# The head of a DLRM tower made by halves of the batch in the ring of bank pairs, its first layer's first half ahead of the last row sums, lone pairs first

**Trace summary.** One profiled execution on the slowest core, in us unless ns is written; L12 is line 12 of the kernel. 1 busy time (PEld: TensorE's weight loads), 2 busy tenths in 40 slices (PEclk: granted clock), 3 DMA queues, 4 the chain that ended last, 5 costly groups with the idle time before them and its releaser, 6 DMA issues.

```text
span 466.2 us, 7691 instructions
## 1 busy us (share of the span) xinstructions
PE 431.8 (93%) x3296; PEld 222.8 (48%) x3296; DVE 302.7 (65%) x284; ACT 33.9 (7%) x53; POOL 241.9 (52%) x260
## 2 busy tenths in 40 slices
PE   0878997799999999999989999999999999989996
PEld 0545665467667677676533333333333333324442
DVE  0046767288878787888658788878798787860000
ACT  1120000000010000000100000000100000000222
POOL 5777777777447777777777777777400000000000
PEclk9999999799999999999989999999999999989999
DMA  7433344245434444445313232322211100000000
GB/s 258 122 70 101 101 110 120 49 111 127 119 91 119 118 118 118 116 120 125 90 48 96 69 75 71 74 71 74 63 45 47 45 1 0 1 0 0 1 0 0
DMA packets 24051, 35.94 MB, mean 77 GB/s; under 512 B 6321, under 2 KB 7089, under 8 KB 24018
## 3 DMA queue, kind: packets, MB, share of 16 engines
q1 hardware_dynamic: 15826, 27.05, 19.9%
q0 software_dynamic: 8192, 8.40, 9.4%
HBM read 35.43 MB, written 0.00 MB: 76 GB/s over the span
## 4 chain that ended last, share of the span: by engine, by line
PE 79%; POOL 12%; issue 5%; DMA 2%; DVE 2%; ACT 1%; ACTq 0%; DVEq 0%
PE banks L550 44%; PE row_sums L514 23%; POOL gathered L335 12%; PE banks L570 5%; PE banks L578 3%; PE banks L493 3%; DMA gathered<-in_tbl,ids_sb 2%; PE row_sums L570 1%; DVE products L431 1%; DVE products L437 1%; DMA ids_sb<-in_ids 0%; DVE products L439 0%; ACT fields L374 0%; ACT fields L385 0%; PE banks L585 0%
## 5 line engine op out<-in xcount | busy, mean ns | idle before, releaser
L335 POOL DMA_INDIRECT gathered<-in_tbl,ids_sb x256 | 241.7, 944 | 90.5 <-issue 74.7
L550 PE MATMUL banks<-fields,kernels 64*128 64x256 f32 (+1 forms) x1536 | 243.4, 460 | 1.9 <-DVE products L431 1.1
L550 PEld LDWEIGHTS banks<-fields,kernels 64*128 64x128 f32 x1536 | 140.7, 187 | 103.1 <-DVE products L425 41.8
L431 DVE TENSOR_TENSOR products<-banks,fields 128x1024 f32<-128x1024 f32 x116 | 134.6, 1216 | 52.7 <-PE banks L550 52.7
L425 DVE TENSOR_TENSOR products<-banks,fields 128x1024 f32<-128x1024 f32 (+1 forms) x128 | 144.3, 1184 | 33.5 <-PE banks L550 33.4
L514 PE MATMUL row_sums<-products,selector 128*32 128x256 f32 (+1 forms) x1488 | 122.5, 462 | 2.1 <-DVE products L439 2.1
L514 PEld LDWEIGHTS row_sums<-products,selector 128*32 128x32 f32 x1488 | 42.4, 111 | 67.5 <-issue 33.2
L493 PE MATMUL banks<-identity_sb,gathered 128*128 128x128 f32 x128 | 20.2, 287 | 25.8 <-DMA gathered<-in_tbl,ids_sb 24.7
L350 ACT ACTIVATE fields<-banks 128x1024 f32<-128x1024 f32 (+1 forms) x25 | 17.7, 717 | 252.0 <-PE banks L493 252.0
L493 PEld LDWEIGHTS banks<-identity_sb,gathered 128*128 128x128 f32 x128 | 13.8, 142 | 37.4 <-issue 14.6
L570 PE MATMUL banks<-sums,w_head 128*128 128x512 f32 x48 | 22.3, 614 | 0.0
(11 more groups left out here) (19 smaller groups left out, 23.1 us busy)
## 6 DMA issues: line engine op xcount, KB each, us to landing
kernels<-in_kernel_stream SPq DMA_DIRECT2D x96, 256.0 KB, 2.7
gathered<-in_tbl,ids_sb POOLq DMA_INDIRECT x256
fields<-in_w_top SPq DMA_DIRECT2D x1, 512.0 KB, 3.7
fields<-in_w_rows SPq DMA_DIRECT2D x1, 512.0 KB, 4.6
w_top_sb<-in_w_top SPq DMA_DIRECT2D x1, 512.0 KB
ids_sb<-in_ids SPq DMA_DIRECT2D x1, 128.0 KB, 2.2
identity_sb<-in_identity SPq DMA_DIRECT2D x1, 64.0 KB, 4.3
sums<-in_dense_t SPq DMA_DIRECT2D x4, 16.0 KB
```

The lines of the kernel that those rows point to most:

```text
L335: nc.gpsimd.indirect_dma_start(gathered[:, slot, t, EMB * odd:EMB * (odd + 1)], None, tables[field], bass.IndirectOffsetOnAxis(ap=ids_sb[: ...
L431: nc.vector.tensor_tensor(made.rearrange("p (u c) w -> p u c w", c=2), inner[:, :, :, :], second.to_broadcast([P, 2, 2, width]), ALU.mult) ...
L550: last = matmul(bank_pair(FILL_OF_STEP[k])[:, chunk, width * i:width * (i + 1)], kernels[rows, load % KERNEL_SLOTS, at:at + P], fields[row ...
```

**Timings so far.**

- median of 3 runs: 469.27 us (467.57 to 469.39)
- profiled execution, its own time: 468.04 us
- its span in the trace: 466.2 us
- PE busy: 431.8 us (93%)
- DVE busy: 302.7 us (65%)
- ACT busy: 33.9 us (7%)
- chain that ended last: PE 79%, POOL 12%, issue 5%
- mean granted TensorE clock: 0.983

**Task.**

```python
pij = jnp.einsum('bpe,dpe,bpd->bp', p, kernel, q)   # 496 field pairs
z = pij @ W.T + b                                   # 256 columns
h = jnp.concatenate([z, dense_ctx], axis=1)         # 272 columns
h = jnp.maximum(h @ W_top1 + b_top1, 0.0)           # 512
h = jnp.maximum(h @ W_top2 + b_top2, 0.0)           # 256
y = h @ W_top3                                      # 1
```

**Modification.** The order of tile pairs puts each group of four lone pairs ahead of the full pairs of the same field couple, so the last steps are full ones. The head's layers become fills of the ring of three bank pairs, by halves of the batch. The two parts of h1 for the first half (which needs only pieces one and two) are issued between the last step and the row sums that follow it; then come h2 of the first half, h1 of the second, y of the first, h2 of the second and y of the second. ScalarE copies the first half's y and SyncE stores it by itself; the second half's first h2 tile is activated as soon as its matmuls are done, and ScalarE and VectorE copy two parts each of the second half's y. The diff leaves out the declarations of semaphores.

```diff
@@ -25,10 +25,10 @@
 
 TILE_PAIRS = []
 for _at, _m in enumerate(PAIR_ORDER):
-    TILE_PAIRS += [[("full", _m, _n)] for _n in PAIR_ORDER[:_at]]
     if _at % 4 == 3:
         _a, _b, _c, _d = PAIR_ORDER[_at - 3:_at + 1]
         TILE_PAIRS.append([("lone", _c, _d), ("lone", _a, _b)])
+    TILE_PAIRS += [[("full", _m, _n)] for _n in PAIR_ORDER[:_at]]
 GROUPS = len(TILE_PAIRS) // 2
 UNITS, GROUP_UNITS = [], []
 for _g in range(GROUPS):
@@ -148,6 +148,18 @@
     for _take in TAKES_BEFORE_SUMS.get(_k, []):
         FILL_OF_TAKE[_take] = len(FILLS)
         FILLS.append(("take", _take))
+
+
+HEAD_FILLS = [("h1", 0, 0), ("h1", 0, 1), ("h2", 0, 0), ("h1", 1, 0), ("h1", 1, 1), ("y", 0, 0), ("h2", 1, 0),
+              ("y", 1, 0)]
+FILL_OF_HEAD = {}
+for _layer in HEAD_FILLS:
+    FILL_OF_HEAD[_layer] = len(FILLS)
+    FILLS.append(("head", _layer))
+
+
+
+HEAD_COPIED = {layer: sum(name != "y" for name, _, _ in HEAD_FILLS[:k + 1]) for k, layer in enumerate(HEAD_FILLS)}
 
 
 def fills_of_kind(kind, k):
...
@@ -243,15 +253,15 @@
         def flat_bank_pair(k):
             return bank_pair(k).rearrange("p a b -> p (a b)")
 
-        def h1_banks(half):
-            pairs = (banks[0], banks[1]) if half == 0 else (banks[2], row_sums)
-            return [pair[:, i, :] for pair in pairs for i in range(2)]
-
-        def h2_banks(half):
-            return [banks[half][:, 0, :], banks[half][:, 1, :]]
-
-        def y_part(quarter):
-            return banks[2][32 * quarter:32 * quarter + 1, 0, 0:BATCH // 4]
+        def half_columns(half):
+            return slice(HALF * half, HALF * (half + 1))
+
+        def y_part(half, quarter):
+            return bank_pair(FILL_OF_HEAD["y", half, 0])[32 * quarter:32 * quarter + 1, 0, 0:P]
+
+        def y_columns(half, quarter):
+            first = HALF * half + P * quarter
+            return slice(first, first + P)
 
         def columns_of(piece):
             first, width = PIECES[piece]
@@ -315,9 +325,12 @@
 
                 sp.wait_ge(filled, FILL_OF_STEP[last_step_of_load(load - KERNEL_SLOTS)] + 1)
                 load_kernels(load)
-            sp.wait_ge(y_ready, 1)
-            sp.dma_start(out.rearrange("b o -> o b"), y_row).then_inc(y_stored, 16)
-            sp.wait_ge(y_stored, 16)
+            stored = out.rearrange("b o -> o b")
+            sp.wait_ge(first_y_ready, 1)
+            sp.dma_start(stored[:, half_columns(0)], y_row[:, half_columns(0)]).then_inc(y_stored, 16)
+            sp.wait_ge(last_y_ready, 2)
+            sp.dma_start(stored[:, half_columns(1)], y_row[:, half_columns(1)]).then_inc(y_stored, 16)
+            sp.wait_ge(y_stored, 32)
 
         @block.gpsimd
         def _(pool):
@@ -368,23 +381,40 @@
                     if BATCHES[b][1][-1] % POSITIONS == POSITIONS - 1:
                         copy_sums(b)
 
-            def relu_tiles(dst, banks_of, made, made_count, bias, ready, tiles, half):
-                act.wait_ge(made, made_count)
-                for t in range(tiles):
-                    last = nc.scalar.activation(dst[:, t, HALF * half:HALF * (half + 1)], banks_of[t],
-                                                ACT.Relu, bias=bias[:, t:t + 1])
-                last.then_inc(ready, 1)
+            def relu_h1(half, part):
+                layer = ("h1", half, part)
+                act.wait_ge(filled, FILL_OF_HEAD[layer] + 1)
+                for i in range(2):
+                    t = 2 * part + i
+                    last = nc.scalar.activation(h1[:, t, half_columns(half)], bank_pair(FILL_OF_HEAD[layer])[:, i, :],
+                                                ACT.Relu, bias=b_head[:, t:t + 1])
+                last.then_inc(head_copied, 1)
+
+            def relu_h2(t, half):
+                return nc.scalar.activation(h2[:, t, half_columns(half)],
+                                            bank_pair(FILL_OF_HEAD["h2", half, 0])[:, t, :],
+                                            ACT.Relu, bias=b_top2_sb[:, t:t + 1])
 
             act.wait_ge(head_bias_ready, 1)
-            for half in range(HALVES):
-                relu_tiles(h1, h1_banks(half), h1_made, half + 1, b_head, h1_ready, H1_TILES, half)
-            for half in range(HALVES):
-                relu_tiles(h2, h2_banks(half), h2_made, half + 1, b_top2_sb, h2_ready, H2_TILES, half)
-            act.wait_ge(y_made, 1)
+            relu_h1(0, 0)
+            relu_h1(0, 1)
+            act.wait_ge(filled, FILL_OF_HEAD["h2", 0, 0] + 1)
+            relu_h2(0, 0)
+            relu_h2(1, 0).then_inc(head_copied, 1)
+            relu_h1(1, 0)
+            relu_h1(1, 1)
+            act.wait_ge(filled, FILL_OF_HEAD["y", 0, 0] + 1)
             for quarter in range(4):
-                last = nc.scalar.activation(y_row[:, BATCH // 4 * quarter:BATCH // 4 * (quarter + 1)],
-                                            y_part(quarter), ACT.Copy)
-            last.then_inc(y_ready, 1)
+                last = nc.scalar.activation(y_row[:, y_columns(0, quarter)], y_part(0, quarter), ACT.Copy)
+            last.then_inc(first_y_ready, 1)
+            act.wait_ge(first_h2_made, 1)
+            relu_h2(0, 1)
+            act.wait_ge(filled, FILL_OF_HEAD["h2", 1, 0] + 1)
+            relu_h2(1, 1).then_inc(head_copied, 1)
+            act.wait_ge(filled, FILL_OF_HEAD["y", 1, 0] + 1)
+            for quarter in range(2):
+                last = nc.scalar.activation(y_row[:, y_columns(1, quarter)], y_part(1, quarter), ACT.Copy)
+            last.then_inc(last_y_ready, 1)
 
         @block.vector
         def _(dve):
@@ -443,6 +473,11 @@
                     if BATCHES[b][1][-1] == GROUPS - 1:
                         add_last_sums(b)
 
+            dve.wait_ge(filled, FILL_OF_HEAD["y", 1, 0] + 1)
+            for quarter in range(2, 4):
+                last = nc.vector.tensor_copy(y_row[:, y_columns(1, quarter)], y_part(1, quarter))
+            last.then_inc(last_y_ready, 1)
+
         @block.tensor
         def _(pe):
             matmul = nc.tensor.matmul
@@ -457,8 +492,12 @@
                     pe.wait_ge(product_ready, fills_of_kind("step", before))
                 elif kind == "take":
                     pe.wait_ge(take_copied, fills_of_kind("take", before))
+                elif kind == "weights":
+                    pe.wait_ge(head_weights_ready, fills_of_kind("weights", before))
+                elif FILLS[before][1][0] == "y":
+                    pe.wait_ge(first_y_ready, 1)
                 else:
-                    pe.wait_ge(head_weights_ready, fills_of_kind("weights", before))
+                    pe.wait_ge(head_copied, HEAD_COPIED[FILLS[before][1]])
 
             def make_head_bias():
                 pe.wait_ge(head_inputs_loaded, 16 * 4)
@@ -523,6 +562,44 @@
             make_head_weights(1, 2)
             pe.wait_ge(selector_ready, 1)
             pe.wait_ge(head_bias_ready, 1)
+
+            def make_h1(half, part):
+                fill = FILL_OF_HEAD["h1", half, part]
+                wait_bank_pair(fill)
+
+                pieces = sum(first < HALF * (half + 1) for first, _ in PIECES)
+                pe.wait_ge(sums_copied, (ROW_TILES - 1) * pieces)
+                pe.wait_ge(last_sums_added, pieces)
+                for tile in range(ROW_TILES):
+                    for i in range(2):
+                        t = 2 * part + i
+                        last = matmul(bank_pair(fill)[:, i, :], w_head[:, tile, P * t:P * (t + 1)],
+                                      sums[:, tile, half_columns(half)], start=tile == 0, stop=tile == ROW_TILES - 1)
+                last.then_inc(filled, 1)
+
+            def make_h2(half):
+                fill = FILL_OF_HEAD["h2", half, 0]
+                wait_bank_pair(fill)
+                for parts in range(2):
+                    pe.wait_ge(head_copied, HEAD_COPIED["h1", half, parts])
+                    for t in range(H2_TILES):
+                        for part in range(2 * parts, 2 * parts + 2):
+                            last = matmul(bank_pair(fill)[:, t, :], w_top2_sb[:, part, P * t:P * (t + 1)],
+                                          h1[:, part, half_columns(half)], start=part == 0, stop=part == H1_TILES - 1)
+                        if half == 1 and t == 0 and parts == 1:
+                            last.then_inc(first_h2_made, 1)
+                last.then_inc(filled, 1)
+
+            def make_y(half):
+                fill = FILL_OF_HEAD["y", half, 0]
+                wait_bank_pair(fill)
+                pe.wait_ge(head_copied, HEAD_COPIED["h2", half, 0])
+                for part in range(H2_TILES):
+                    for quarter in range(4):
+                        last = matmul(y_part(half, quarter), w_top3_sb[:, part:part + 1],
+                                      h2[:, part, y_columns(half, quarter)],
+                                      start=part == 0, stop=part == H2_TILES - 1, tile_position=(0, 32 * quarter))
+                last.then_inc(filled, 1)
 
             takes_here = 0
```

(44 more changed lines are left out.)

**Effect.** The edit saved 1.7% of the run time.

The changed kernel took 460.86 us, median of five runs (459.14 to 461.07), against 469.21 us (467.57 to 469.39) for the kernel before: a ratio of 0.9833, 95% interval 0.9807 to 0.9860. The forecast of 463.8 us went the right way, but was about 3 us too high, and the median lies 0.4 us under the lower end of the range (461.3 us); the gain is 8.35 us where 5.3 us had been added up.

What follows compares the result with a forecast made beforehand. TensorE was taken to set the pace from the last row sums to the second layer's end, then a chain through ScalarE and the store. Terms: 2.1 + 1.8 + 2.0 - 0.6 = 5.3 us; forecast 463.8 us, range 461.3 to 466.6.

Steps and rivals of the forecast that it cites:

- The gap ahead of the last row sums: TensorE's 2.13 us idle before the last sums should vanish, filled by some 13.8 us of the first half's first layer.
- The lower clock behind that gap: In the last sums and first layer, the granted clock falls to 0.66; about 1.8 us return if no gap starts it.
- The tail by halves: After the second layer, only one activation, half the last layer and two copies per engine follow, saving 2.0 us.
- the extra last layer: The first half's last layer, now inside TensorE's stream, should cost about 0.6 us.
- moving the lone pairs should shift the gather-bound start by under 1 us either way: At the kernel's start, where PE and VectorE wait for gathers and takes, the new order changes under 1 us.

**Why the prediction went the right way and stopped 3 us short.**

The kernel became faster by 8.35 us (469.21 to 460.86 us). The forecast had added up 5.3 us, all of it in the head, the three layers that follow the last step. (From 469.27 us that gives 464.0 us; the 463.8 us forecast lie 0.2 us under their own sum.) The larger part did come from there: from the end of the steps to the end of the span the profile before has 52.76 us and the profile after 47.90 us, so 4.86 us, and with the head's part of the change alone the kernel took 463.76 us against 468.32 us.

The rest lies ahead of the head, where the forecast had nothing: in the two profiles the steps end at 413.39 us and at 409.27 us, 4.12 us apart. About 2.6 us of that are the new order's, since with the order alone the steps ended at 410.81 us. About 1.5 us differ between executions: in the four profiles of kernels with the new order and the take where that order puts it, the steps end at 409.27, 410.81, 411.03 and 412.07 us.

What the order changes for the better is the place of one take, that is, of TensorE's transposes of gathered fields, which empty the buffers that GpSimd gathers into. The first take of the second piece moves from behind step 65 to behind step 62. GpSimd, which stopped there for 10.32 us, stops for 4.00 to 6.79 us in those four profiles, and a wait of TensorE for a gather near 232 us goes, with the stretch of lower clock behind it. Moving that one take in the otherwise unchanged kernel before made it 463.28 us against 468.32 us and ended the steps 3.72 us earlier; moving it back in the kernel after made it 465.76 us against 461.94 us and ended them 3.86 us later. The other moves of the order cost some of it, about 1.1 us by the ends of the steps (3.72 against 2.6 us). With the order alone TensorE waits 0.83 us for a gather near 270 us, which it doesn't with the one take moved; the remainder stays open.

**The gap ahead of the last row sums, put at 2.1 us: right.** TensorE waited 2.13 us there for VectorE's last products, and with the first half's first layer issued ahead of the sums no wait is left. With that layer issued behind the sums, a gap of 1.40 us came back. It is smaller than 2.13 us with the last steps full ones, for which VectorE has one operation where a lone step takes two; with the new order alone it was 1.40 us too.

**The lower clock behind that gap, put at 1.8 us: the size right, the cause too simple.** In the profiled execution before, the granted clock was 0.66 over the 5 us from 415 us (0.50 from 418 to 419 us), and the time from the first of the last sums to the 37th entry of the first layer was 19.06 us (415.52 to 434.58 us). In the kernel with only the new order, where the clock stayed at 1.00, it was 17.41 us (412.20 to 429.61 us). So 1.65 us hung on it. But the kernel before with the one take moved had the same gap of 2.13 us and no drop, and the two kernels with a gap of 1.40 us had none. So the gap doesn't bring the drop every time; what else decides stays open, and the 1.65 us are the head's only in executions that have the drop. The Trainium skill, "TensorE: Matmul & The Clock Gate", section "Part 1: The HAM clock gate", says that the array's clock has two levels, 1.2 and 2.4 GHz, set by how busy the array has been, and that how many matmuls run at the lower one varies between runs of the same kernel. These traces agree: the 0.50 is the lower level and the 1.00 the higher one, and from 80 to 90 us two profiles of the kernel after have 1.00 and 0.67.

**The tail by halves, put at 2.0 us, and 0.6 us for the extra last layer: right.** From the second layer's end to the span's end it was 5.65 us before and 3.69 us after, so 1.96 us, and the first half's last layer costs 0.55 us in the stream. The terms add up to 2.13 + 1.65 + 1.96 - 0.55 = 5.19 us, and the head became 4.86 us shorter. The 0.33 us between them is what is left over; most of it would be the second layer, which takes 7.07 + 7.08 us in two halves and took 13.75 us in one piece.

**The step that failed: "moving the lone pairs should shift the gather-bound start by under 1 us either way".** It looked only at the start and took the rest for unchanged. At the start it held: the last take of the first piece, which waits for its gather, goes on at 84.43 us before and at 84.55 us with the order alone. But with the order alone the steps ended 2.6 us earlier, and the kernel took 463.28 us against 468.32 us, 5.0 us off. The price of the late take lay 100 us behind its cause, as a wait for a gather at the beginning of the third piece; in the trace before, GpSimd's single wait of 10.32 us for TensorE was the sign of it.

**Why the parts sum to more than the whole.** Order alone 5.0 us and head alone 4.6 us make 9.6 us, the whole is 8.35 us in the first set of runs and 6.4 us in the last one (468.34 to 461.94 us). 2.4 us of the order's gain lie in the old head: 0.73 us of shorter gap and the 1.65 us of clock, both of which the new head takes away as well, so 7.2 us are left to compare. The rest differs from execution to execution: in the second profile of the kernel after the mean clock from 80 to 90 us is 0.67 where the first has 1.00, GpSimd stops for 6.79 us, and the steps end at 412.07 us, not 409.27 us.

**What to carry to other kernels.**

When a reordering shifts which step a rule of placement picks, look at every instruction that the rule places, and at what it releases: a take, load or copy that frees a buffer can hold another engine for microseconds, and the bill may come 100 us later as a wait with another name. A single long wait of an engine off the critical path, like GpSimd's 10.32 us, is worth following forward to whoever needs its work next. Before a gain in one pair of profiles is put down to a change, take a second profile of the same kernel: here two of them ended the steps 2.8 us apart (409.27 and 412.07 us). Work that depends only on old results can be laid into the last wait of a pipeline, and is worth about that wait: 1.3 us of the head here, for a wait of 1.40 us.

**What was not expected of the hardware.**

The same gap of 2.13 us in front of the same sums was followed by a granted clock of 0.66 in one kernel and of 1.00 in another, and waits of 1.82 us and 2.79 us by 0.66. Such a stretch adds a price of its own to the wait ahead of it: 1.65 us behind the 2.13 us. And a gather's late start was invisible where it happened; in the kernel before TensorE was 10.00 us busy of 10 us in ten of the twelve windows between 100 us and 220 us.
